# Self-attention heads: other PSUM banks for the maximum row and the output, one exponential of 1280 columns, low halves on POOL alone

## The diff under test

The maximum row gets bank 7 and waits only until the row before it has been copied; the turned scores wait for the exponentials instead. The outputs of all heads go to bank 6, so a weighing waits for the normalisation of the head before. The three banks of turned scores become one PSUM tensor, read by one exponential of 1280 columns. The bias ln(P_SCALE) of the exponential moves into the scaling of the maxima, which also takes the minus sign from the row copy. VectorE's subtraction of 768 columns goes, and POOL subtracts all 1280.

```diff
...
         V = sb("v_halves", [P, QT, HS, 2 * DS + 1], F16)
         p32 = sb("p32_s", [P, 2, P_COLS])
         ph, pl = sb("ph_s", [P, 2, P_COLS], F16), sb("pl_s", [P, 2, P_COLS], F16)
-        ln_p = sb("ln_p_s", [P, 1])
         mx, m16 = sb("mx", [P, HS, QT]), sb("m16_s", [P, HS, QT], F16)
         orec = sb("orec", [P, 2, QT])
         stats, mv = sb("stats_t", [P, QT, 6]), sb("mv_t", [P, QT, 2])
         rs = sb("rs_t", [P, 7, QT])
-        bank = [ctx.enter_context(nc.psum_tensor(f"bank{i}", [P, 512], F32)) for i in range(8)]
+        low_banks = [ctx.enter_context(nc.psum_tensor(f"bank{i}", [P, 512], F32)) for i in range(3)]
+        turned_scores = ctx.enter_context(nc.psum_tensor("turned_scores", [P, 3, 512], F32))
+        high_banks = [ctx.enter_context(nc.psum_tensor(f"bank{i}", [P, 512], F32)) for i in (6, 7)]
+        bank = [b[:] for b in low_banks] + [turned_scores[:, i, :] for i in range(3)] + [b[:] for b in high_banks]
+        O_BANK, ROW_BANK = bank[6], bank[7]
+        shift = math.log(P_SCALE) * Q_SCALE * Q_SCALE * math.sqrt(DS) / M_UNIT
         oT = o_all.rearrange("p a t n -> p a (t n)")
         o_att = xn
...
 
         T_AT = {0: (3, 0), 1: (4, 0), 3: (4, 384), 2: (5, 0)}
         P_AT = {k: (b - 3) * 512 + o for k, (b, o) in T_AT.items()}
-        POOL_AT = P_COLS - 512
+        POOL_AT = 0
 
         def stacked(w):
             return QS if w == "Wq" else KS
...
 
             @block.gpsimd
             def _(pool):
-                nc.gpsimd.memset(ln_p[:], math.log(P_SCALE)).then_inc(small_set, 1)
                 nc.gpsimd.memset(V[:, :, :, DS:DS + 1], KV_SCALE).then_inc(small_set, 1)
+                pool.wait_ge(small_set, 1)
+                nc.gpsimd.memset(KS[3 * DS:3 * DS + 1], M_UNIT).then_inc(small_set, 1)
                 pool.wait_ge(small_set, 2)
-                nc.gpsimd.memset(KS[3 * DS:3 * DS + 1], M_UNIT).then_inc(small_set, 1)
-                pool.wait_ge(small_set, 3)
                 for n in range(HS):
                     pool.wait_ge(s_high, n + 1)
                     if n >= 2:
...
 
                     pe.wait_ge(m_ready, n + 1)
                     if n >= 1:
-                        pe.wait_ge(s_exp, n)
+                        pe.wait_ge(row_set, n)
                     for t in range(QT):
-                        i = add(bank[5][0:1, t * P:(t + 1) * P], m16[:, n, t:t + 1], keep.ident16[:], t == 0, True)
+                        i = add(ROW_BANK[0:1, t * P:(t + 1) * P], m16[:, n, t:t + 1], keep.ident16[:], t == 0, True)
                     i.then_inc(r_ready, 1)
 
                 def head_scores_turned(n):
                     pe.wait_ge(row_set, n + 1)
+                    if n >= 1:
+                        pe.wait_ge(s_exp, n)
                     for k in (0, 1, 3, 2):
                         b, o = T_AT[k]
                         add(bank[b][:, o:o + T - k * P], KS[0:3 * DS + 1, n, k * P:(k + 1) * P],
...
 
                 def weigh(n):
 
-                    at = bank[6 + n % 2][:, 0:QT * (DS + 1)].rearrange("p (t n) -> p t n", n=DS + 1)
-                    pe.wait_ge(s_low, n + 1)
+                    at = O_BANK[:, 0:QT * (DS + 1)].rearrange("p (t n) -> p t n", n=DS + 1)
                     pe.wait_ge(s_low_pool, n + 1)
-                    if n >= 2:
-                        pe.wait_ge(s_norm, n - 1)
+                    if n >= 1:
+                        pe.wait_ge(s_norm, n)
                     for t in range(QT):
                         for k in range(t + 1):
                             cols = slice(P_AT[k] + (t - k) * P, P_AT[k] + (t - k + 1) * P)
...
 
                 def row(n):
                     act.wait_ge(r_ready, n + 1)
-                    nc.scalar.activation(QS[3 * DS:3 * DS + 1, n, :], bank[5][0:1, :], ACT.Copy,
-                                         scale=-1.0).then_inc(row_set, 1)
+                    nc.scalar.activation(QS[3 * DS:3 * DS + 1, n, :], ROW_BANK[0:1, :], ACT.Copy).then_inc(row_set, 1)
 
                 def exps(n):
                     act.wait_ge(st_ready, n + 1)
                     if n >= 2:
-                        act.wait_ge(s_low, n - 1)
                         act.wait_ge(s_low_pool, n - 1)
-                    for b in range(3):
-                        cols = slice(b * 512, min((b + 1) * 512, P_COLS))
-                        i = nc.scalar.activation(p32[:, n % 2, cols], bank[3 + b][:, 0:cols.stop - cols.start], ACT.Exp,
-                                                 bias=ln_p[:], scale=1.0 / (Q_SCALE * Q_SCALE * math.sqrt(DS)))
-                    i.then_inc(s_exp, 1)
-
-                act.wait_ge(small_set, 3)
+                    nc.scalar.activation(p32[:, n % 2, :], turned_scores[:].rearrange("p b n -> p (b n)")[:, 0:P_COLS],
+                                         ACT.Exp, scale=1.0 / (Q_SCALE * Q_SCALE * math.sqrt(DS))).then_inc(s_exp, 1)
+
+                act.wait_ge(small_set, 2)
                 row(0)
                 exps(0)
                 for n in range(HS):
...
                         i = nc.vector.tensor_reduce(mx[:, n, t:t + 1], bank[b][:, o:o + (t + 1) * P], X_AXIS, ALU.max)
                     i.then_inc(s_max, 1)
                     dve.wait_ge(s_max, n + 1)
-                    nc.vector.tensor_scalar(m16[:, n, :], mx[:, n, :], 1.0 / M_UNIT, None, ALU.mult).then_inc(m_ready, 1)
+                    nc.vector.tensor_scalar(m16[:, n, :], mx[:, n, :], -1.0 / M_UNIT, shift, ALU.mult,
+                                            ALU.add).then_inc(m_ready, 1)
 
                 def norm(n):
 
-                    at = bank[6 + n % 2][:, 0:QT * (DS + 1)].rearrange("p (t n) -> p t n", n=DS + 1)
+                    at = O_BANK[:, 0:QT * (DS + 1)].rearrange("p (t n) -> p t n", n=DS + 1)
                     dve.wait_ge(av_ready, n + 1)
                     nc.vector.reciprocal(orec[:, n % 2, :], at[:, :, DS]).then_inc(s_rec, 1)
                     dve.wait_ge(s_rec, n + 1)
...
                 for n in range(HS):
                     if n + 2 < HS:
                         maxima(n + 2)
-                    dve.wait_ge(s_high, n + 1)
-                    nc.vector.tensor_tensor(pl[:, n % 2, 0:POOL_AT], p32[:, n % 2, 0:POOL_AT], ph[:, n % 2, 0:POOL_AT],
-                                            ALU.subtract).then_inc(s_low, 1)
                     if n >= 1:
                         norm(n - 1)
                 norm(HS - 1)
...
```

More of the change, by code:

```diff
@@ L775, in self_attention @@
                                                      sem("row_set"))
-        st_ready, s_exp, s_high, s_low, s_low_pool = (sem("st_ready"), sem("s_exp"), sem("s_high"), sem("s_low"),
-                                                      sem("s_low_pool"))
+        st_ready, s_exp, s_high, s_low_pool = sem("st_ready"), sem("s_exp"), sem("s_high"), sem("s_low_pool")
         av_ready, s_rec, s_norm = sem("av_ready"), sem("s_rec"), sem("s_norm")
@@ L925, in weigh @@
                     i.then_inc(av_ready, 1)
-                pe.wait_ge(small_set, 3)
+                pe.wait_ge(small_set, 2)
                 pe.wait_ge(masks_loaded, 32)
```

## The program it belongs to

```python
q = (x @ Wq.T).reshape(B, S, H, Dh).transpose(0, 2, 1, 3)
k = (x @ Wk.T).reshape(B, S, H, Dh).transpose(0, 2, 1, 3)
v = (x @ Wv.T).reshape(B, S, H, Dh).transpose(0, 2, 1, 3)
q = _rope_embed(q)
k = _rope_embed(k)
scores = jnp.einsum('bhqd,bhkd->bhqk', q, k) / jnp.sqrt(jnp.asarray(Dh, x.dtype))
scores = scores + causal
attn = jax.nn.softmax(scores, axis=-1)
out = jnp.einsum('bhqk,bhkd->bhqd', attn, v)
```

## Baseline

| what | value |
|---|---|
| time, median of 3 runs | 2006.77 us (2005.03 to 2011.1) |
| the profiled execution's own time | 2007.3 us |
| its span | 2005.5 us |
| busy over the span: TensorE / VectorE / ScalarE / POOL | 94% / 61% / 65% / 58% |
| starts of POOL's subtraction in the heads, us | 1721.10, 1726.53, 1731.80, then every 3.97 to 1779.37, and 1782.32 |
| granted TensorE clock, 1720 to 1735 us, share of full speed | 0.75 |
| granted TensorE clock, 1735 to 1765 us | 1.00 |
| ScalarE / VectorE / TensorE / POOL busy in the 15 us from 1750 | 13.16 / 13.00 / 10.49 / 4.62 us |

### Its profile

One profiled execution on the slowest core, in us unless ns is written; L12 is line 12 of the kernel. 1 busy time (PEld: TensorE's weight loads), 2 busy tenths in 40 slices (PEclk: granted clock), 3 DMA queues, 4 the chain that ended last, 5 costly groups with the idle time before them and its releaser, 6 DMA issues. The chain is left out here.

```text
span 2005.5 us, 54057 instructions
## 1 busy us (share of the span) xinstructions
PE 1881.4 (94%) x23292; PEld 1292.1 (64%) x23292; DVE 1228.6 (61%) x1804; ACT 1313.4 (65%) x1605; POOL 1167.2 (58%) x577
## 2 busy tenths in 40 slices
PE   6879999999999999999999999999999979678998
PEld 3347777777777777777777777777767643444443
DVE  6986667666766666676667666766521146656543
ACT  5647776777777777767776777777788706645441
POOL 4537777777777777776776777677789810120000
PEclk9999999999999999999999999999999989887999
DMA  7300000000000000000000000000022000005210
GB/s 228 103 5 2 6 6 2 6 6 2 2 6 6 2 2 6 6 2 2 6 6 2 2 6 2 2 2 2 2 67 100 2 2 22 1 1 179 95 63 22
DMA packets 32742, 49.46 MB, mean 25 GB/s; under 512 B 2808, under 2 KB 18808, under 8 KB 32512
## 3 DMA queue, kind: packets, MB, share of 16 engines
q1 hardware_dynamic: 32512, 46.06, 7.1%
HBM read 43.96 MB, written 1.05 MB: 22 GB/s over the span
## 5 line engine op out<-in xcount | busy, mean ns | idle before, releaser
L312 POOL TENSOR_TENSOR pl<-p,ph 128x1024 f16<-128x1024 f32 x512 | 1084.2, 2139 | 405.9 <-ACT ph L556 405.8
L628 DVE TENSOR_REDUCE cmx<-slot 128x2 f32<-128x1024 f32 x512 | 623.7, 1224 | 254.5 <-PE slot L360 254.2
L549 ACT ACTIVATE p<-slot 128x1024 f32<-128x1024 f32 x512 | 496.5, 1021 | 251.2 <-PE slot L376 251.2
L556 ACT ACTIVATE ph<-p 128x1024 f16<-128x1024 f32 x512 | 510.9, 1049 | 0.0
L401 PE MATMUL pv<-vt,ph 128*128 128x129 f16 x3072 | 387.7, 221 | 6.4 <-POOL pl L312 3.5
L403 PE MATMUL pv<-vt,pl 128*128 128x65 f16 x3072 | 371.0, 193 | 0.0
L401 PEld LDWEIGHTS pv<-vt,ph 128*128 128x128 f16 x3072 | 277.1, 97 | 112.1 <-issue 88.8
L349 PE MATMUL slot<-w_hl,store 128*128 128x128 f16 x4608 | 299.0, 219 | 0.3 <-ACT p L549 0.3
L349 PEld LDWEIGHTS slot<-w_hl,store 128*128 128x128 f16 x4608 | 276.3, 98 | 5.7 <-ACT p L549 0.7
L403 PEld LDWEIGHTS pv<-vt,pl 128*128 128x128 f16 x3072 | 279.0, 98 | 0.0
L337 PE MATMUL slot<-store,w_hl 128*128 128x256 f16 x1980 | 251.9, 272 | 0.3
(11 more groups left out here) (189 smaller groups left out, 2125.2 us busy)
## 6 DMA issues: line engine op xcount, KB each, us to landing
store<-in_ctxT SPq DMA_DIRECT2D x32, 384.0 KB, 3.7
store<-in_L_ffn_w_in SPq DMA_DIRECT2D x8, 1024.0 KB, 7.5
store<-in_L_ffn_w_out SPq DMA_DIRECT2D x8, 1024.0 KB, 5.5
store<-in_L_xattn_Wo SPq DMA_DIRECT2D x1, 2048.0 KB, 10.1
w_raw<-in_wk_pairs SPq DMA_DIRECT2D x8, 192.0 KB, 2.4
w_raw<-in_wv_pairs SPq DMA_DIRECT2D x8, 192.0 KB, 2.4
p<-in_x SPq DMA_DIRECT2D x4, 256.0 KB, 3.3
store<-in_x SPq DMA_DIRECT2D x1, 1024.0 KB, 5.7
```

The costliest lines, as they stand in the source:

```text
L312: nc.gpsimd.tensor_tensor(PL[:, k % P_RING], p32[:, k % P32_RING], ph[:, k % P_RING], ALU.subtract).then_inc(pl_ready, 1)
L549: nc.scalar.activation(p32[:, k % P32_RING], W[:].rearrange("p h n -> p (h n)"), ACT.Exp, scale=EXP_SCALE).then_inc(exp_done, 1)
L556: nc.scalar.activation(ph[:, k % P_RING], p32[:, k % P32_RING], ACT.Copy).then_inc(ph_ready, 1)
L628: nc.vector.tensor_reduce(cmx[:, p % 2, :, 2 * (b % 2) + unit % 2, b // 2], W[:], X_AXIS, ALU.max).then_inc(m_red, 1)
```

## On the chip

Slower: a run takes 0.65% more time than it did.

| | before | after |
|---|---|---|
| time, median | 2006.89 us (2005.03 to 2011.1, 6 runs) | 2020.68 us (2018.81 to 2021.61, 6 runs) |
| the profiled execution's span | 2005.5 us | 2018.6 us |
| first to last start of POOL's subtraction | 61.2 us | 75.2 us |
| scaling of the maxima, ns: least / median / most | 169 / 528 / 533 | 169 / 1272 / 2080 |

The ratio of the runs is 1.0065, 95% interval 1.0055 to 1.0076: slower by 13.8 us between the medians.

What follows compares the result with a forecast made beforehand. A loop, not an engine, bounds the self-attention heads: POOL's intervals go from 61.2 to about 74.3 us; less 1.2, plus 0.7, gives plus 12.6, and one or two more for the clock: 2020.5 us, range 2013 to 2026.

Steps and rivals of the forecast that it cites:

- POOL's 1280 columns take 2.6 us: Self-attention heads: POOL's subtraction, grown from 512 to 1280 columns, was estimated at 2.6 us.
- The next scaling is ready 3.03 us after the row matmuls: Self-attention heads: the scaling, ready at 3.03 us, meets POOL's subtraction started at 2.38 and waits for its end, about 5.0.
- The third head's scaling is already blocked: Start of the self-attention heads: POOL's first subtraction already blocks the third head's scaling, so the slow state is there at once.
- 5.1 us a head: Self-attention heads after the change: waiting for POOL's end at about 5.0 us plus a hop of 0.1 gives 5.1.
- the clock apart, as one or two us: TensorE, idler after the change, is granted the lower clock: one or two us more, beside the plus 12.6.
- Fourteen intervals of 5.1 and one of 2.7, about 74.3 us: The fifteen intervals between POOL's subtraction starts in the self-attention heads: about 74.3 us after, against 61.2 before.
- The earlier start gives back 1.2 us: Start of the self-attention heads: an earlier start was to save 1.2 us.
- the longer last subtraction costs 0.7: End of the self-attention heads: POOL's longer last subtraction was to add 0.7 us.
- 0.35 had been foreseen: Self-attention heads: one exponential of 1280 columns should save about 0.35 us a head.
- the loop: Self-attention heads: row matmuls, high halves, POOL's subtraction, then the scaling waiting for POOL's end; 5.1 us a head.
- The way to the other side: Self-attention heads: scaling slips between two subtractions, 3.1 to 3.3 us a head, about 1996 us; faster by over 0.3% given 0.07.

## Afterwards

### Why the prediction was right

The main cause of the loss: VectorE's scaling of the four row maxima, an instruction that reads and writes SBUF only, does not finish while POOL's SBUF subtraction is in flight. With 1280 columns on POOL that instruction takes 2.6 us, and the maximum row, the high halves and POOL's next subtraction all hang on the scaling (the high halves because they stand behind the copy of the row in ScalarE's program). The scaling takes 0.17 us with POOL idle and up to 2.08 us beside it. With the maxima in PSUM, and otherwise only one wait of TensorE moved, it took 0.16 us in every head, and the kernel took 1996.69 us instead of 2020.68.

The Trainium skill states this rule, in "SBUF — State Buffer", section "SBUF: two separate sides": VectorE and GpSimd (POOL) share one pair of SBUF ports as an exclusive lock, held for the whole instruction, and of a GpSimd instruction and a VectorE instruction in a mode that uses two ports the later one fully blocks. The traces agree: in each of the heads shown the scaling ends 0.02 to 0.03 us after POOL's instruction. The Trainium skill, in "VectorE: DVE Perf Modes", section "What auto-detection actually checks", ties the use of both ports by a one-source instruction to source and destination in SBUF, with outermost dimensions that are even or equal; by that rule a source in PSUM sets the scaling free, and the 161 ns of the run with the maxima in PSUM agree.

Point by point, the step of the prediction first and then what was measured:

- *POOL's 1280 columns take 2.6 us*, from 1.16 for 512 and 2.14 for 1024: measured 2.60 to 2.62.
- *The next scaling is ready 3.03 us after the row matmuls, POOL starts at 2.38, so the scaling is caught*: after the change the scaling starts at 3.02 and POOL at 2.38.
- *The third head's scaling is already blocked*: it starts at 1722.36 and takes 2.08 us, to 1724.44; POOL's first subtraction runs from 1721.81 to 1724.41. From there every scaling is caught, fourteen of sixteen in all.
- *5.1 us a head*: 5.06 to 5.08 in six of the first fourteen intervals and 5.26 to 5.28 in eight, where TensorE's row matmuls ran at the low clock. The prediction kept the clock apart, as one or two us; eight intervals longer by 0.2 us make 1.6.
- *Fourteen intervals of 5.1 and one of 2.7, about 74.3 us*: these terms add up to 74.1, a slip of 0.2 us. Measured were 75.2: 72.6 from the first start to the fifteenth, and a last one of 2.6. Without the 1.6 us of the clock that is 73.6, so at the full clock the intervals were sized a little too long, and with the clock the stage came out inside what was foreseen.
- *The earlier start gives back 1.2 us, the longer last subtraction costs 0.7*: from the first scaling to POOL's first start the time fell from 8.31 to 7.04 us, and the last subtraction grew from 1.93 to 2.60. In absolute time POOL started later, though (1721.81 against 1721.10), because what precedes the heads took 2.0 us longer in this trace (first scaling at 1714.77 against 1712.79). What follows POOL's last subtraction took 2.2 us less. The prediction has a term for neither; that the two cancel is luck, and one trace on each side does not show whether they belong to the change.
- *The gains of the change are real, but off the loop*: the exponential of a head went from 1.61 to 1.22 us (0.35 had been foreseen), and with VectorE's 768 columns given back to it, the rest of the change brought the kernel from 2005.49 to 1999.28 us. With 1280 columns on POOL the exponential is done well before the high halves that read it start (1752.86 + 1.22 = 1754.08 against 1756.74 in one head), so shortening it moves nothing between the first head and the last.
- *The way to the other side*, heads at 3.1 to 3.3 us and 1996 us if the scaling escapes: it did not happen in this kernel, but the kernel with the maxima in PSUM, where the scaling runs free, took 3.26 us a head and 1996.69 us. There a loop of row matmuls, scores, reductions and scaling sets the step: TensorE's row starts at 1752.15, the reductions at 1753.46, the scaling at 1755.18 and the next row at 1755.40.

Moving POOL's share alone into the kernel before cost 17.7 us (2023.21 against 2005.49). The rest of the change without it gained 6.2 us. The two do not simply add to the 13.8 us of the whole. In the traces with POOL's share moved alone and with the whole change, fourteen intervals between POOL's starts sum to the same 72.6 us, and the rest of the change saves 1.3 us before POOL's first subtraction and 0.9 us at the last. Once the row matmuls wait for the scaling, the loop holds nothing that the rest speeds up; with POOL's share moved alone, an exponential still released the row matmuls in five of the earlier heads. What that costs apart from the clock was not separated.

### What to carry to other kernels

Before work is moved from VectorE to POOL, look for the small VectorE instructions between SBUF and SBUF that lie on the critical chain: such an instruction of four elements a partition was held here until POOL's instruction in flight had ended, for up to 2 us. Compare the duration of such an instruction with POOL idle and with POOL busy; the wait shows as duration and not as idle time. Giving it a source in PSUM was a small edit here that took it out of POOL's way and turned a loss of 13.8 us into a gain of 8.8 (1996.69 against 2005.49).

The loop also rests on an order in ScalarE's program, the copy of the maximum row ahead of high halves that do not read it. Whether another order would loosen the loop was not run.

### What the runs showed of the hardware that was not expected

The four-element scaling with its input in PSUM took 161 to 163 ns in all 16 heads, in 14 of them inside a subtraction of POOL, although its output went to SBUF while POOL was writing there, and the reductions could write their result to PSUM at the same cost as to SBUF (1.69 against 1.68 us for the four).

The exclusion shows the other way round too. In the last two heads of the kernel before, VectorE's subtraction of 768 columns (SBUF to SBUF, 0.96 us) started 0.05 us ahead of POOL's 512 columns, and these took 1.93 us instead of 1.16.

In the kernel after, the granted clock moved between 1.2 and 2.4 GHz with the same work in each head, and an interval took 5.27 or 5.07 us accordingly; TensorE had stood idle for 0.7 to 2.4 us before the row matmuls. With TensorE waiting about 0.45 us there in each head, as with the maxima in PSUM, the clock stayed at 1.00 from 1735 to 1765 us.
